# The last batch's context products, half of a down product, and who rounds the last inner rows

**Profile.** How to read it: one execution, slowest core, us unless ns; L and a number is a source line. 1 busy time by engine, 2 the same in 40 slices (tenths; PEclk the granted TensorE clock), 3 DMA queues, 4 the chain that set the end, 5 groups by cost and what they waited for, 6 DMA issues and landing times.

```text
span 303.4 us, 4086 instructions
## 1 busy us (share of the span) xinstructions
PE 277.2 (91%) x1464; PEld 205.8 (68%) x1464; DVE 227.8 (75%) x477; ACT 145.9 (48%) x231; POOL 100.9 (33%) x74
## 2 busy tenths in 40 slices
PE   0999999999998999898989899899989999987974
PEld 0589999999996875455567477577558668654552
DVE  1779788998885895226798986996996895829980
ACT  1456597722864323243439247446634826224530
POOL 2105570002001000041345942960971773700800
PEclk9999999999999999999999999999999999999999
DMA  7999990086089945466430417408317200010002
GB/s 211 387 312 392 364 382 9 1 300 255 0 275 321 342 172 176 125 210 180 181 113 0 130 42 247 134 2 274 106 43 232 83 15 0 1 31 0 1 1 63
DMA packets 23140, 46.38 MB, mean 153 GB/s; under 512 B 1307, under 2 KB 9499, under 8 KB 22095
## 3 DMA queue, kind: packets, MB, share of 16 engines
q1 hardware_dynamic: 23118, 46.11, 45.8%
HBM read 44.47 MB, written 1.64 MB: 152 GB/s over the span
## 4 chain that ended last, share of the span: by engine, by line
PE 73%; DVE 14%; issue 4%; ACT 4%; DMA 2%; POOL 0%; SPq 0%; DVEq 0%; ACTq 0%
PE bank L565 10%; PE bank L567 10%; PE bank L566 9%; PE bank L804 8%; PE bank L826 6%; PE bank L753 5%; PE psS L721 5%; PE psS L565 4%; PE psS L566 4%; PE psS L567 4%; DMA w_k<-in_Wk 2%; PE bank L575 2%; DVE hid L1423 2%; PE bank L816 1%; PE psS L584 1%
## 5 line engine op out<-in xcount | busy, mean ns | idle before, releaser
L511 POOL TENSOR_TENSOR ctxT_lo<-ctxT_raw,ctxT_hi 128x1448 fp32r<-128x1448 f32 (+1 forms) x10 | 32.8, 3283 | 57.7 <-ACT ctxT_hi L994 57.7
L518 POOL TENSOR_TENSOR ctx_lo<-ctx_raw,ctx_hi 128x1536 fp32r<-128x1536 f32 (+2 forms) x15 | 36.3, 2449 | 12.0 <-ACT ctx_hi L1001 12.0
L1050 ACT ACTIVATE tt<-bank,col 112x512 f32<-112x512 f32 (+1 forms) x26 | 17.9, 687 | 27.4 <-PE bank L804 26.2
L804 PE MATMUL bank<-w_gate,h3T 128*112 128x512 bf16 (+1 forms) x104 | 26.9, 381 | 3.6 <-DVE hid L1423 2.9
L826 PE MATMUL bank<-w_down,hidT 128*112 128x512 bf16 (+1 forms) x112 | 25.6, 380 | 1.4 <-ACT hidT L1067 1.4
L804 PE MATMUL bank<-w_up,h3T 128*112 128x512 bf16 (+1 forms) x104 | 26.7, 379 | 0.0
L565 PE MATMUL bank<-hT_hi,w_lo 128*128 128x400 f32 x64 | 22.6, 353 | 0.0
L567 PE MATMUL bank<-hT_hi,w_hi 128*128 128x400 f32 x64 | 22.1, 345 | 0.0
L566 PE MATMUL bank<-hT_lo,w_hi 128*128 128x400 f32 x64 | 22.1, 345 | 0.0
L804 PEld LDWEIGHTS bank<-w_gate,h3T 128*112 128x112 bf16 (+1 forms) x104 | 12.3, 124 | 14.1 <-DVE hid L1423 4.3
L826 PEld LDWEIGHTS bank<-w_down,hidT 128*112 128x112 bf16 (+1 forms) x112 | 13.4, 125 | 10.9 <-ACT hidT L1067 1.9
(11 more groups left out here) (203 smaller groups left out, 747.9 us busy)
## 6 DMA issues: line engine op xcount, KB each, us to landing
ctx_raw<-in_ctx_rows SPq DMA_DIRECT2D x7, 1280.0 KB
ctxT_raw<-in_ctx_cols SPq DMA_DIRECT2D x7, 724.0 KB, 4.6
ctxT_raw<-in_ctx_cols SPq DMA_DIRECT2D x7, 720.0 KB, 9.2
raw<-in_w_gateT SPq DMA_DIRECT2D x1, 4096.0 KB, 21.6
raw<-in_w_downT SPq DMA_DIRECT2D x1, 4096.0 KB, 14.9
w_down<-in_w_upT SPq DMA_DIRECT2D x2, 1024.0 KB, 22.7
raw_rest<-in_w_upT SPq DMA_DIRECT2D x2, 1024.0 KB, 22.0
x<-in_x SPq DMA_DIRECT2D x2, 672.0 KB, 10.1
```

What stands on the lines that cost most here:

```text
L511: pool.tensor_tensor(ctxT_lo[:, :, t0:t1], ctxT_raw[:, :, t0:t1], as_f32(ctxT_hi[:, :, t0:t1]), ALU.subtract).then_inc(ctxT_ready[hf], 1)
L518: pool.tensor_tensor(ctx_lo[par][0:r, j0:j1, :], ctx_raw[par][0:r, j0:j1, :], as_f32(ctx_hi[0:r, j0:j1, :]), ALU.subtract).then_inc(ctx_re ...
L804: mm = pe.matmul(gu_bank(f, c)[i][0:n, :], h3T[:, k, 0:n], w[:, k, c * 512:(c + 1) * 512], start=(k == 0), stop=(k == KD - 1))
L1050: act.activation(tt[c % 2][0:n, :], gu_bank(f, c)[0][0:n, :], ACT.Tanh, scale=sg[par][0:n, :]).then_inc(t_ready, 1)
```

**Starting point.**

- time, median of 3: 305.35 us (304.81 to 305.38)
- the profiled execution's own time: 305.39 us
- its span in the profile: 303.4 us
- granted TensorE clock: 0.999 of full speed
- PE busy: 277.2 us (91%)
- DVE busy: 227.8 us (75%)
- ACT busy: 145.9 us (48%)
- POOL busy: 100.9 us (33%)

**Reference program.**

```python
def attn(x):                                  # gated scan
    g, v, d = x @ Wg.T + bg, x @ Wv.T + bv, x @ Wd.T + bd
    return scan_causal(sigmoid(g) * tanh(v), a=0.001 + 0.998 * sigmoid(d))

def xattn(q, ctx):
    s = (q @ Wq.T) @ (ctx @ Wk.T).T / sqrt(512)
    return softmax(where(mask == 0, -inf, s)) @ (ctx @ Wv.T)

def bitlinear(x, w):                          # rows to int8 steps, weights to -1, 0, 1
    s = 127 / clip(max(abs(x), axis=-1), 1e-5)
    t = 1 / clip(mean(abs(w)), 1e-5)
    return (clip(round(x * s), -128, 127) / s) @ (clip(round(w * t), -1, 1) / t).T

def ffn(x):                                   # 512 -> 2048 -> 512
    return bitlinear(silu(bitlinear(x, w_gate)) * bitlinear(x, w_up), w_down)

x = x + attn(layernorm(x))
x = x + xattn(layernorm(x), ctx)
x = x + ffn(layernorm(x))
```

**Patch.**

1. TensorE, last batch: the down product of tile 4 is cut into three pieces (8, 3 and 5 of its 16 products). The context products of batch 7 come after the first piece, the second piece comes before `turn_y`, and the third between `turn_y` and `xv`. All four gate and up chunks of tile 5 come after `xv`.
2. ScalarE: the split of y goes ahead of tile 5's first tanh, and ScalarE rounds columns 1024 to 2047 of the inner rows of tiles 5 and 6 (`round_second`), each after the tanhs and before the copies of that tile.
3. VectorE: it rounds only the first half of those rows (`round_first`); the scale of tile 5 comes two steps earlier; the result of tile 4 moves behind `y_lo`, and `hidden(5, 0)` behind the sums of tile 6.

```diff
@@ -319,6 +319,7 @@
         max_last_ready = sem("max_last_ready")
         hsc_ready = sem("hsc_ready")
         hqi_ready = sem("hqi_ready")
+        hqi_ready_a = sem("hqi_ready_a")
         hid_turned = sem("hid_turned")
         hidT_ready = sem("hidT_ready")
         down_mm = sem("down_mm")
@@ -806,8 +807,9 @@
                     mm.then_inc(done, 1)
 
             def turn_hid(f, half, to):
-                n, last = ROWS[f], f == NT - 1
-                pe.wait_ge(hqi_ready, f + 1 + (half if last else 0))
+                n = ROWS[f]
+
+                pe.wait_ge(*((hqi_ready_a, f - NT + 3) if half == 1 and f >= NT - 2 else (hqi_ready, f + 1)))
                 if half == 1 and f < NT - 2:
 
                     pe.wait_ge(yT_ready, 2 * (f + 2) + 1)
@@ -816,15 +818,16 @@
                     t = pe.transpose(to.bitcast(BF16)[:, i * n:(i + 1) * n], hqi[0:n, cols_of(k)].bitcast(BF16), ident_b[0:n, 0:n])
                 t.then_inc(hid_turned, 1)
 
-            def down(f, to):
+            def down(f, to, k0=0, k1=KI):
                 n = ROWS[f]
                 if f == 0:
                     pe.wait_ge(tern_ready, 3 * QC)
-                for i in range(KI):
+                for i in range(k0, k1):
                     if i % (KI // 2) == 0:
                         pe.wait_ge(hidT_ready, 2 * f + 1 + i // (KI // 2))
                     mm = pe.matmul(to[0:n, :], hidT[:, i, 0:n], w_down[:, i, :], start=(i == 0), stop=(i == KI - 1))
-                mm.then_inc(down_mm, 1)
+                if k1 == KI:
+                    mm.then_inc(down_mm, 1)
 
             def both(b, f):
 
@@ -889,14 +892,17 @@
             b, f, last = B - 1, NT - 2, NT - 1
             turn_p(b)
             turn_hid(f - 1, 1, psT)
-            down(f - 1, bank[5])
-            pv(b, parts=(0,))
+            down(f - 1, bank[5], 0, KI // 2)
+            pv(b, parts=(0, 1))
             turn_q3(f, True)
-            pv(b, parts=(1, 2))
-            gate_up(f, 0)
+            pv(b, parts=(2,))
+            down(f - 1, bank[5], KI // 2, KI - 5)
+
+            pe.wait_ge(h3T_ready, f + 1)
             turn_y(b)
+            down(f - 1, bank[5], KI - 5, KI)
             xv(last)
-            for c in range(1, NC):
+            for c in range(NC):
                 gate_up(f, c)
             turn_q3(last, False)
             for c in range(NC):
@@ -1058,6 +1064,13 @@
                 if n >= 2:
                     act.wait_ge(hid_ready_p, n - 1)
                 act.activation(ups[n % 2][0:ROWS[f], :], gu_bank(f, c)[1][0:ROWS[f], :], ACT.Copy).then_inc(up_copied, 1)
+
+            def round_second(f, src):
+
+                n = ROWS[f]
+                act.wait_ge(hsc_ready, f + 1)
+                act.wait_ge(hid_turned, 2 * f)
+                act.activation(hqi[0:n, I // 2:I], src[0:n, I // 2:I], ACT.Copy, scale=hsc[0:n, :]).then_inc(hqi_ready_a, 1)
 
             def copy_hid(f, half, at):
                 act.wait_ge(hid_turned, 2 * f + half + 1)
@@ -1135,8 +1148,8 @@
             p_hi(b)
             copy_hid(f - 1, 1, psT)
             scale_y(b)
+            y_hi(b)
             tanh_gate(f, 0, f % 2)
-            y_hi(b)
             tanh_gate(f, 1, f % 2)
             for c in range(2, NC):
                 tanh_gate(f, c, f % 2)
@@ -1145,8 +1158,10 @@
                 tanh_gate(last, c, last % 2)
                 if c < NC - 1:
                     copy_up(c + 2)
+            round_second(f, hid)
             copy_hid(f, 0, bank[2])
             copy_hid(f, 1, psT)
+            round_second(last, hid_last)
             copy_hid(last, 0, bank[3])
             copy_hid(last, 1, psT)
 
@@ -1463,6 +1478,9 @@
                 dve.wait_ge(hq_step, n0 + 2)
                 dve.reciprocal(hr[0:n, :], ha[0:n, :]).then_inc(hq_step, 1)
                 dve.wait_ge(hq_step, n0 + 3)
+                if last:
+
+                    dve.wait_ge(hqi_ready_a, 1)
                 dve.tensor_scalar(hsc[0:n, :], hr[0:n, :], cf[par][0:n, :], 127.0, ALU.mult, ALU.mult).then_inc(hsc_ready, 1)
 
             def round_hidden(f, par):
@@ -1473,6 +1491,12 @@
                     dve.wait_ge(hid_turned, 2 * f)
 
                 dve.tensor_scalar(hqi[0:n, :], hid[0:n, :], hsc[0:n, :], None, ALU.mult).then_inc(hqi_ready, 1)
+
+            def round_first(f, src):
+                n = ROWS[f]
+                dve.wait_ge(hsc_ready, f + 1)
+                dve.wait_ge(hid_turned, 2 * f)
+                dve.tensor_scalar(hqi[0:n, 0:I // 2], src[0:n, 0:I // 2], hsc[0:n, :], None, ALU.mult).then_inc(hqi_ready, 1)
 
             def down_scale(f, par):
                 n = ROWS[f]
@@ -1570,11 +1594,12 @@
             p_lo(b)
             softmax_inv(b)
             ln3_quant(f, f % 2)
-            result(f - 1)
             copy_q3(f)
             y_lo(b, 0)
+            result(f - 1)
+            dve.wait_ge(res_ready, f)
+            ln3_stats(last, last % 2)
             hidden(f, 0)
-            ln3_stats(last, last % 2)
             hidden(f, 1)
             ln3_quant(last, last % 2)
             copy_q3(last)
@@ -1585,9 +1610,11 @@
             last_max(0)
             last_max(1)
             last_gate(last, 1)
+            hidden_scale(f, f % 2)
             last_max(2)
             last_gate(last, 2)
-            quant_hidden(f, f % 2)
+            round_first(f, hid)
+            down_scale(f, f % 2)
             last_gate(last, 3)
             last_max(3)
             c, n = NC - 1, ROWS[last]
@@ -1599,14 +1626,8 @@
             dve.wait_ge(hid_ready, NC * f + 3)
             dve.tensor_reduce(hm4_last[0:n, c:c + 1], hc, AX.X, ALU.max, apply_absolute_value=True).then_inc(max_last_ready, 1)
             hidden_scale(last, last % 2)
-            dve.wait_ge(hsc_ready, last + 1)
-            dve.wait_ge(hid_turned, 2 * last)
-
-            for half in range(2):
-                part = slice(half * I // 2, (half + 1) * I // 2)
-                dve.tensor_scalar(hqi[0:n, part], hid_last[0:n, part], hsc[0:n, :], None, ALU.mult).then_inc(hqi_ready, 1)
-                if half == 0:
-                    down_scale(last, last % 2)
+            round_first(last, hid_last)
+            down_scale(last, last % 2)
             result(f, psY)
             result(last)
 
```

**Predicted.** The prediction took the last 45 us to be a chain of TensorE products and VectorE steps. Reordering 0.85 plus rounding 1.05 made 1.9 us less, so 303.4 us, range 302.5 to 304.4.

**Effect.** The kernel now needs 0.62% less time.

| | before | changed |
|---|---|---|
| median (lowest to highest), 7 runs each | 305.33 us (304.81 to 306.16) | 303.11 us (302.41 to 304.24) |
| ratio, 95% interval | | 0.9938 (0.9916 to 0.9959) |
| profiled execution's own time, its span | 305.39, 303.4 us | 302.71, 300.7 us |
| PE, DVE, ACT, POOL busy | 277.2, 227.8, 145.9, 100.9 us | 277.0, 226.0, 148.0, 101.4 us |

A forecast was written before the change was run, and what follows sets the result against it.

The forecast's parts named there:

- the reordering: Last batch on TensorE: hiding the wait before the last value product, less what VectorE gives back, gains 0.85 us.
- the rounding: At the end, tiles 5 and 6: earlier scale and VectorE rounding only a half leave a gain of 1.05 us.
- VectorE takes back most of the earlier value product: Both gate chunks now precede the last tile's normalisation on VectorE, giving most back; gain 0.85 us.
- the 1.20 us wait ahead of the last value product: TensorE's idle time before L773's product is hidden by reordered products; value product ends at 270.2, not 272.7.
- POOL's low part of the context: POOL's residual pieces, ending near 262.6 and at 263.84, both hold the earlier context products back a little.
- VectorE's second chunk: Waits for its gate group (272.8) and a 0.69 us tanh; starts near 273.7, not at 274.54.
- VectorE's half: VectorE rounds a half in 0.75 us, as a half of the last tile took, instead of the whole in 1.74.
- The scale: Scale behind the whole rounding, 0.9 us, comes earlier; counted in the 1.9 us before ScalarE's half.
- ScalarE's half: Rounding of 1024 columns ahead of ScalarE's two copies, estimated 1.1 us; leaves only about 1.05 of the 1.9 us.
- The feared other side: Last q3i 0.5 us late from paired gate chunks, ScalarE's roundings delaying both sets of copies: 306.0 us; slower given 0.03.

**Why the prediction was right, and which terms were off.**

The forecast was 303.4 us, 1.9 less; the median came out at 303.11, inside the range of 302.5 to 304.4. The medians differ by 2.2 us, with an interval of 1.3 to 2.6 us by the ratio; the traces give the change itself 1.57 us. That the sum came out near is in part luck: of its two terms the reordering was put at 0.85 us and gave 0.23, the rounding was put at 1.05 and gave 1.35.

**The main cause** is that TensorE no longer waits for the whole rounding of tile 5. From the last tile's q3i (its rounded normalised rows) to tile 5's first down product it is 10.65 us instead of 12.00: 1.35 of the 1.57 us. With this part alone the kernel ran in 303.58 us (ratio 0.9949, 0.9928 to 0.9970); with the reordering alone in 304.76 (0.9985, 0.9965 to 1.0005). The 1.35 us has two halves. The rounding starts 0.46 us sooner, 8.09 us after the q3i instead of 8.55, because its scale is formed earlier. And from the rounding's start to the down product it is 2.56 us instead of 3.45, because a 0.75 us half on VectorE stands ahead of the first transpose instead of a 1.74 us operation, while ScalarE rounds the rest beside it.

**The reordering**: right was the step that VectorE takes back most of the earlier value product, because it now forms both gate chunks of tile 5 between the last tile's sums and its normalisation. With the gate groups and VectorE's first chunk moved back ahead, the value product ended 1.3 us later and the last q3i still came 0.32 us earlier. The step that failed is the one that hid the 1.20 us wait ahead of the last value product. That product was to end 2.5 us sooner (270.2 instead of 272.7), 1.73 of it by the gate and up groups that moved behind it; from tile 4's first down product it ended 1.92 us sooner (12.41 instead of 14.33), so that 0.19 us was won from the wait and not the 0.8 that was counted on. TensorE's work up to the second gate group is the same in both orders, so only idle time can be won there, and small gaps of about 1.0 us came in: 0.31 for POOL's low part of the context (2.38 us long, needed sooner now), 0.4 up to the turn of y, which waits for ScalarE's scaled context, and 0.3 for the split of y into high and low parts. I had seen the first and summed too little for it and nothing for the others. The absolute times hide this miss: VectorE's second chunk starts at 273.78 us, where I had put it (273.7), but 0.49 us of that is that the changed trace runs that much early already ahead of the change.

**The rounding**: VectorE's half took the 0.75 us that I had read from the last tile, ScalarE's 1.14 where I had estimated 1.1. Two steps were off. The scale, 0.9 us long, was to come off the path whole; but the row maximum and the gate chunk that now stand behind it came 0.72 and 0.43 us later, and the rounding started 0.46 us sooner, so that VectorE had its part done 1.45 us sooner and not 1.9. And ScalarE's half was to take back 0.85 us of the 1.9, which left the 1.05, but took 0.10 of the 1.45. It is now the operation that the down product waits for, but it lies almost wholly beside VectorE's half and the first transposes. A part of this is how I added up ScalarE's chain: tanh, rounding and copy start 0.59 and 1.04 us apart (285.92, 286.51, 287.55) while their rows are 0.69 and 1.14 us long, since rows of one engine that follow one another without a wait overlap by 0.1 us. The Trainium skill, "ScalarE: Activation LUTs", section "What ACT_TABLE_LOAD costs", says that "Back-to-back ACTIVATEs overlap by ≈ 93 ns", and the trace agrees.

**What I had not priced** is a collision in the kernel before. Tile 5's rounding took 1.74 us there beside a POOL multiply, and tile 4's, of the same size with POOL idle, 1.29. With POOL's multiply held until the rounding was done, and nothing else changed, it took 1.29 us and the down product came 0.46 us sooner (11.54 us after the q3i); the medians could not show so little. So 0.46 us of the stretch's old length was this collision, all of it behind the rounding's start (2.99 us to the down product instead of 3.45), and one more wait in the old kernel took it away without a second engine's help. When VectorE rounds all four halves, the collision is worse (1.76 us instead of 0.74, 304.84 us in all); when POOL's multiply is also held back there, the kernel runs in 303.56 us. Measured from tile 4's first down product to tile 6's: 35.71 us in the changed kernel, 36.98 with all halves on VectorE, 35.98 with these and POOL held back. So ScalarE's share is worth 1.27 us as the kernel stands, and 1.00 of that is that VectorE's second half no longer meets POOL; relief of VectorE is the other 0.27. All of that 0.27 is won in tile 6: tile 5's down product, measured in the same way, comes 0.13 us sooner when VectorE rounds both halves and POOL waits (30.51 us, against 30.64). These prices come from one trace each; the distances repeat within 0.04 us between kernels with the same code in that stretch (12.00 twice, 10.65 three times, 20.18 and 20.22, 19.96 to 19.99).

The feared other side, ScalarE's roundings holding up both sets of copies, did not come: tile 5's costs it 0.32 us of TensorE's wait, tile 6's none, since it starts at 290.70, under tile 5's down products. No run moved the scale alone, so what it is worth by itself is not shown, only that the rounding starts 0.46 us sooner with it.

**What to carry to other kernels.**

When a stage rounds or casts a whole row before the next engine can begin, cut it where the next engine's work is cut, and look at what the other engines do beside it before choosing who takes the second half: here the choice was worth 0.27 us of work and 1.00 us of a collision, and a single wait that holds the other engine back cured the collision as well. Moving products ahead of a wait pays only the idle time that is left after the producers of the moved products are counted; here 1.20 us became 0.2. For changes of half a per cent, measure start-to-start distances from a common instruction, since the start of the same product scattered by 1.1 us between traces and the stretch behind the last result by 0.7.

**What the runs showed of the hardware.**

- VectorE's rounding from SBUF to SBUF (float32 to int16, by a column) and POOL's multiply of two SBUF tensors wait for each other. Rounding of 1024 columns: 0.74 to 0.76 us alone, 1.76 beside a POOL multiply that had started first. POOL's multiply of 512 columns: 1.27 us alone, 1.72 where a VectorE half had started first (285.94 against 286.10 in the changed kernel). The kernel before shows it with another POOL operation too: where POOL still worked on the low part of the context for 1.1 us (until 204.30 and 228.91 us), roundings of 2048 columns started at 203.22 and 227.81 took 2.16 and 2.18 us, and 1.29 with POOL idle. The Trainium skill, "SBUF — State Buffer", section "Who interferes with whom", states this as an exclusive lock: VectorE in a mode that uses both of its ports, which `tensor_scalar` can enter, and POOL share a port pair, and who issues first has it for the whole instruction. The runs agree on the order and on the size within about 0.2 us: the blocked operation ends 0.1 to 0.2 us sooner than if it had started where the other's row ends.
- VectorE's row maxima were not touched by it: two of 512 columns took 1.36 us in the kernel before, from 282.84, under POOL's multiplies, and single ones 0.67 to 0.69 us there and elsewhere. The same section says that a reduction never contends on trn2; the trace agrees.
- Rounding 512 columns from PSUM took VectorE as long as 1024 from SBUF: the last tile's q3i 0.75 us, a half of its inner rows 0.74 to 0.75 us, both float32 to int16 by a column.
